# Alternating the order of two product groups in an adjacency pass, and dividing attention sums in four pieces from ScalarE copies

## What was changed

In the adjacency pass, tiles from the fifth on with an even number run the mask products first and the support products second; odd ones keep support first. At a chunk end ScalarE copies `t_O` and `t_D` to SBUF after the first exponential of the next chunk, and the next chunk's first value products wait for these copies. VectorE divides in pieces of one block of 128 columns, one per task group, from the second step of the next chunk on. The projection comes one step later, and so do the routing tasks.

```diff
                         pe.wait_ge(s_mask, b.n + 1)
-                        support(b, nb)
-                        edges(b, first, nb)
+                        if b.n % 2:
+                            support(b, nb)
+                            edges(b, first, nb).then_inc(s_free, 1)
+                        else:
+                            edges(b, first, nb)
+                            support(b, nb).then_inc(s_free, 1)
...
-        tasks[first[c + 1] + 1][2].append(("proj", c))
+        tasks[first[c + 1] + 2][2].append(("proj", c))
...
-        tasks[first[EARLY] + 3 + c][2].append(("turn", c))
-    tasks[first[EARLY] + 9][0].append(("logits", 0))
-    tasks[first[EARLY] + 17][0].append(("rank", 0))
+        tasks[first[EARLY] + 4 + c][2].append(("turn", c))
+    tasks[first[EARLY] + 10][0].append(("logits", 0))
+    tasks[first[EARLY] + 18][0].append(("rank", 0))
...
-                    pe.wait_ge(s_os, c + 1)
+                    pe.wait_ge(s_os, QCH[c][0] + QCH[c][1])
...
                 if c and n == first[c]:
-                    pe.wait_ge(s_os, c)
+                    pe.wait_ge(s_copy, 2 * c)
...
+            def copied(c):
+                w = width[c]
+                a.wait_ge(s_pv, first[c + 1])
+                if c:
+                    a.wait_ge(s_m, number["proj", c - 1] + 1)
+                    a.wait_ge(s_os, QCH[c][0])
+                a.copy(os_[:, 0:w], O[:, 0:w]).then_inc(s_copy, 1)
+                a.copy(rec[:, 0:w], D[:, 0:w]).then_inc(s_copy, 1)
...
+                if c and n == first[c]:
+                    copied(c - 1)
...
-            def divide(c):
-                w = width[c]
-                v.wait_ge(s_pv, first[c + 1])
-                v.reciprocal(rec[:, 0:w], D[:, 0:w]).then_inc(s_rec, 1)
-                v.wait_ge(s_rec, c + 1)
-                v.tensor_tensor(os_[:, 0:w], O[:, 0:w], rec[:, 0:w], ALU.mult).then_inc(s_os, 1)
+            def divide(b):
+                c, part = b // 4, slice(b % 4 * P, (b % 4 + 1) * P)
+                v.wait_ge(s_copy, 2 * c + 2)
+                v.reciprocal(rec[:, part], rec[:, part]).then_inc(s_rec, 1)
+                v.wait_ge(s_rec, b + 1)
+                v.tensor_tensor(os_[:, part], os_[:, part], rec[:, part], ALU.mult).then_inc(s_os, 1)
...
-                    if g == 2 and c and n == first[c]:
-                        divide(c - 1)
+                    part = 3 * (n - first[c]) + g - 3
+                    if c and 0 <= part < 4:
+                        divide(4 * (c - 1) + part)
...
-            divide(len(QCH) - 1)
+            for b in range(QCH[-1][0], NB):
+                divide(b)
```

More of the change, by code:

```diff
@@ L325, in edges @@
                                           start=b.start, stop=False, skip_group_check=True, tile_position=(0, r))
-                m.then_inc(s_free, 1)
+                return m
             pe.wait_ge(T["s_c"], 16 * 7)
@@ L1422, in attention_program @@
         NR, two = tile("NR", [P, 2, BANK], BF16), T["two"]
-        s_in, s_zero, s_s, s_e, s_pv, s_os, s_rec, s_m, s_mr, s_dve, s_nm, s_sq = map(
-            sem, ("in", "zero", "s", "e", "pv", "os", "rec", "m", "mr", "dve", "nm", "sq"))
+        s_in, s_zero, s_s, s_e, s_pv, s_copy, s_os, s_rec, s_m, s_mr, s_dve, s_nm, s_sq = map(
+            sem, ("in", "zero", "s", "e", "pv", "copy", "os", "rec", "m", "mr", "dve", "nm", "sq"))
         block = ctx.enter_context(nc.Block())
@@ L1577, in _ @@
                              scale=float(HD) ** -0.5).then_inc(s_e, 1)
+                if c and n == first[c]:
+                    copied(c - 1)
                 b0, nb = SHARES[0]
-                if n == first[EARLY] + 1:
+                if n == first[EARLY] + 2:
                     a.wait_ge(s_sq, EARLY)
@@ L1582, in _ @@
                                  scale=1.0 / C).then_inc(E["s_rt"], 1)
-                if n == first[EARLY] + 10:
+                if n == first[EARLY] + 11:
                     a.wait_ge(E["s_ex"], 1)
                     a.activation(E["pr"][:, 0:nb, :], E["pr"][:, 0:nb, :], ACT.Exp).then_inc(E["s_exd"], 1)
+            copied(len(QCH) - 1)
         @block.vector
@@ L1658, in _ @@
             for n, (c, kb, i) in enumerate(steps):
-                k = n - first[EARLY] - 2
+                k = n - first[EARLY] - 3
                 if k == 0:
@@ L1670, in _ @@
                 for g in range(3):
-                    if g == 2 and c and n == first[c]:
-                        divide(c - 1)
+                    part = 3 * (n - first[c]) + g - 3
+                    if c and 0 <= part < 4:
+                        divide(4 * (c - 1) + part)
                     for what in tasks[n][g]:
                         task(what)
-                if n >= first[EARLY] + 17:
+                if n >= first[EARLY] + 18:
                     next(second, None)
                     next(second, None)
-                elif n >= first[EARLY] + 9:
+                elif n >= first[EARLY] + 10:
                     next(first_half, None)
-            divide(len(QCH) - 1)
+            for b in range(QCH[-1][0], NB):
+                divide(b)
             for what in closing:
```

## The computation

```python
# graph part
node_support = node_adj_norm @ h                       # "support" products, f32
hp = (node_adj > 0).astype(hW.dtype) @ hW              # mask products; the kernel
hm = (node_adj < 0).astype(hW.dtype) @ hW              # multiplies the masks by hW @ a
...
# transformer part, 4 heads of 32, causal over 3327 positions
scores = jnp.einsum('bhtd,bhsd->bhts', q, k) / jnp.sqrt(jnp.float32(HD))
scores = jnp.where(causal[None, None], scores, jnp.float32(-1e+30))
att = jax.nn.softmax(scores, axis=-1)
y = jnp.einsum('bhts,bhsd->bhtd', att, v)
x = x + y @ wo.T
# then RMS norm, a router over 8 experts (top 2) and the experts
```

## Where the time went without the edit

| what | value |
|---|---|
| timed runs | 1633.92 median, 1633.31 to 1635.62 |
| profiled execution: its time, its span | 1634.63, 1632.8 |
| TensorE busy | 1444.3 (88%) |
| VectorE busy | 1070.2 (66%) |
| ScalarE busy | 657.4 (40%) |
| stretch 144 to 237 (second sweep) | TensorE 88.32, VectorE 53.01, granted clock 0.96 |
| stretch 1000 to 1432 (attention) | TensorE 394.69, VectorE 270.69, ScalarE 163.73, granted clock 0.96 |
| ScalarE copy of 128x512 f32 out of PSUM (line 303) | 587 ns median |
| last reciprocal and product (256 columns) | 1.76 and 0.42, starting at 1427.97 and 1429.76 |

### One profiled run, no edit

The page is one execution under the profiler, slowest core; times in us unless marked ns, Lnnn a source line. Parts: engine busy times, 40 slices in busy tenths (PEclk is TensorE's granted clock), DMA queues, the critical chain, the costliest instruction groups (busy, mean ns, idle before and its releaser), DMA issues. The chain is left out here.

```text
span 1632.8 us, 23250 instructions
## 1 busy us (share of the span) xinstructions
PE 1444.3 (88%) x9630; PEld 711.1 (44%) x9630; DVE 1070.2 (66%) x1487; ACT 657.4 (40%) x585; POOL 101.5 (6%) x109
## 2 busy tenths in 40 slices
PE   4898996879999999999895788898999999989992
PEld 4343346434444444444343343333333333467772
DVE  5555543688888888888277867778676665035654
ACT  3000000477767767767155211343434444533330
POOL 0000000000000000000000000000000003500256
PEclk9899997989999999999896859999999999989996
DMA  4576740242232232220101234000000002111233
GB/s 161 182 248 190 242 137 1 84 149 107 84 110 99 84 118 91 84 84 0 44 0 54 77 90 155 2 2 2 2 1 2 2 1 62 41 52 52 71 84 102
DMA packets 58586, 128.67 MB, mean 79 GB/s; under 512 B 6853, under 2 KB 43757, under 8 KB 54765
## 3 DMA queue, kind: packets, MB, share of 16 engines
q1 hardware_dynamic: 55149, 120.31, 22.3%
q0 software_dynamic: 3328, 6.82, 1.4%
HBM read 109.52 MB, written 13.76 MB: 76 GB/s over the span
## 5 line engine op out<-in xcount | busy, mean ns | idle before, releaser
L646 PE MATMUL m_G<-room,m_hw 128*128 128x512 f32 (+1 forms) x1092 | 442.5, 565 | 6.4 <-DVE room L588 6.4
L646 PEld LDWEIGHTS m_G<-room,m_hw 128*128 128x128 f32 x1092 | 208.5, 191 | 242.4 <-issue 225.7
L1616 DVE TENSOR_REDUCE t_pm<-t_M 128x1 f32<-128x512 f32 (+3 forms) x392 | 232.6, 631 | 108.2 <-PE t_M L1468 71.8
L1576 ACT ACTIVATE t_pt<-t_S 128x2048 f32<-128x2048 f32 (+1 forms) x110 | 168.5, 1532 | 298.3 <-PE t_S L1521 182.4
L313 PE MATMUL a_ps<-a_at,H 128*128 128x512 f32 (+1 forms) x364 | 165.8, 598 | 10.8 <-DVE a_mm L263 10.8
L1468 PE MATMUL t_M<-KA,QA 96*32 96x512 bf16 (+3 forms) x1568 | 140.9, 383 | 33.2 <-DVE t_pm L1616 27.3
L588 DVE TENSOR_TENSOR room<-room 128x3328 f32<-128x3328 f32 x42 | 150.8, 3619 | 6.9 <-ACT room L616 4.2
L582 DVE TENSOR_SCALAR room<-NM,Ecol 128x3328 f32<-128x3328 f32 x52 | 101.6, 1953 | 65.9 <-PE m_G L646 64.1
L1468 PEld LDWEIGHTS t_M<-KA,QA 96*32 96x32 bf16 x1568 | 39.7, 97 | 171.5 <-DVE t_pm L1616 146.5
L1515 PE MATMUL t_S<-Q,K 32*128 32x512 f32 (+3 forms) x880 | 109.3, 567 | 3.0 <-ACT t_pt L1576 0.4
L313 PEld LDWEIGHTS a_ps<-a_at,H 128*128 128x128 f32 x364 | 67.9, 197 | 97.7 <-issue 80.6
(11 more groups left out here) (289 smaller groups left out, 1758.8 us busy)
## 6 DMA issues: line engine op xcount, KB each, us to landing
a_at<-in_adjT SPq DMA_DIRECT2D x26, 896.0 KB, 4.8
room<-in_adjT SPq DMA_DIRECT2D x14, 1664.0 KB, 6.6
a_at<-in_adjT SPq DMA_DIRECT2D x26, 768.0 KB, 4.3
XR<-in_adjT SPq DMA_DIRECT2D x6, 1664.0 KB, 7.1
H<-in_adjT SPq DMA_DIRECT2D x6, 1664.0 KB, 7.0
e_xt<-xtable SPq DMA_DIRECT2D x15, 256.0 KB, 3.0
ytable<-e_y SPq DMA_DIRECT2D x15, 256.0 KB, 2.4
q_cs<-in_rope SPq DMA_DIRECT2D x1, 3328.0 KB, 11.0
```

The lines of the kernel that those rows point to most:

```text
L646: m = pe.matmul(G[:, k, 0:w], hw[:, b % 2, h * C:(h + 1) * C], ys[n % NY][:, c0:c0 + w], start=(n == 0), stop=(n == HEADS * NB - 1), skip_ ...
L1576: a.activation(pt[:, n % 2, :, col:w], S[:, :, col:w], ACT.Exp, scale=float(HD) ** -0.5).then_inc(s_e, 1)
L1616: v.tensor_reduce(pm[:, kc, h, s:s + 1], bank[:, 0:w], AX, ALU.max).then_inc(s_mr, 1)
```

## Forecast, written ahead of the run

The prediction took TensorE to bound both the adjacency pass and the chunk ends. It summed 1633.9 - 6 (seams) - 14 (stops) + 1.2 (last division) = 1615 and predicted 1615.5 us, 8 in 10 between 1608 and 1625.

## Measured

New time over old: 0.9902, so faster.

The changed kernel takes 1618.0 us (median, 1616.6 to 1619.07) against 1633.62 for the kernel before in the same comparison: ratio 0.9902, 95% interval 0.9887 to 0.9917, so 13.6 to 18.5 us less, about 16. The profiled span is 1615.5 us.

What follows compares the result with a forecast made beforehand.

Steps and rivals of the forecast that it cites:

- Fewer seams in the adjacency pass: Adjacency pass: alternating order halves the changes between support and mask products for 48 tiles, 7.7 us at most, 6 counted.
- The stops at chunk ends: Attention chunk ends: TensorE's stops and value products' waits for the quotient total 18 us; 4 left for small stops, 14 gained.
- the premise that VectorE's pieces fit between its row maxima: Chunk ends: a TensorE step of 8 us covers seven maxima of 0.65 us and three pieces of roughly 1.1 us.
- Copies and split: Chunk ends: two ScalarE copies of about 0.59 us free the accumulators; VectorE divides in pieces of roughly 1.1 us.
- The end: Very last division, exposed: copies of about 0.8 us and smaller pieces add about 1.2 us.
- the 0.5 us per chunk of the forecast: Chunk ends: VectorE's total work grows by about 0.5 us per chunk.
- The strongest way to the other side: Seams cost the same in either order, four pieces stop TensorE four times, longer end: about 1639 us; chance of slower 0.03.

## Looking back

### Why the prediction was right, and which terms were off

The forecast was 1615.5 us, 18 us less than before; the measured time is 1618.0, 16 us less. It was right in direction and in the total, while both of its main terms were off in size, and the closeness of the total is in part luck: the stops gave back much less idle time than forecast, and two things that the forecast did not hold, a higher clock and an adjacency pass without losses, made up for most of it.

**Fewer seams in the adjacency pass.** The step was: a seam between support and mask products costs up to 0.16 us, half of the seams vanish for 48 tiles, some of the gain is lost, 6 us in all. The mechanism holds. A pair of tiles took 6.32 us instead of 6.62, and the second sweep ended 7.4 us sooner. With the alternating order alone the kernel took 1623.2 against 1633.3 us (5.7 to 12.9 less); with the mask products first in every tile, which keeps the number of seams, it took 1632.3, no difference. So the number of seams is the cause, and no discount was due: 48 x 0.15 = 7.2 us fits the 7.4. Why a seam costs 0.15 us, by the change of tiles or of number type, stays open.

**The stops at chunk ends.** The step was: TensorE stands still for 18 us at six chunk ends, 14 of them come back, 1.2 us are lost at the very end, 12.8 net. This was mis-sized. Attention got 9.5 us shorter in the trace (439.2 to 429.7 us), where 12.8 were forecast, and with the adjacency order put back the changed kernel took 1622.9 us, 7.7 to 13.6 less than before. What failed is the premise that VectorE's pieces fit between its row maxima: a TensorE step of 8 us was to cover seven maxima of 0.65 us and three pieces of 1.1. Once a chunk is under way, steps on 512 columns start only 4.0 to 4.7 us apart (kernel after, 1111 to 1147 us), and the two that take the pieces at the fourth end last 5.75 and 7.09 us, stretched by the waits. There VectorE was busy 10.57 of 11 us after the change and TensorE 8.55: a piece costs 0.94 + 0.29 us, four of them (4.9 us) come on top of ten maxima (6.4), and the row-max buffer has only two banks. The long stops turned into small ones of 0.3 to 1.1 us; the waits for row maxima fell by only 3.8 us (22.0 to 18.2), and TensorE's total idle time by 4.6 (38.5 to 33.9). With the adjacency order put back and the 26 reciprocals left out, the kernel took 1603.3 us, about 18 us less than with them, for 24.6 us of VectorE work. A chunk end is still paced by VectorE, which the forecast did not see.

**What the forecast had left out** partly made up for that: the clock. Before the change, at the fourth end, behind a stop of about 3 us TensorE's granted clock fell to 1.2 GHz for some microseconds, and eight value products took 1.93 us instead of 1.03. Over the attention the lost clock, (1 - granted clock) x time, went from 15.3 to 8.8 us, and TensorE's busy time for the same products from 400.8 to 395.8. By the Trainium skill, "TensorE: Matmul & The Clock Gate", section "HAM oscillation — how this bites in real kernels", long idle gaps throttle TensorE so that the work behind them starts cold; at five of the six ends of the kernel before the rows agree. Not every part of it is certain: two other traces whose attention code is that of the kernel before had this stretch at 436.6 us, with 13.7 and 14.0 us of lost clock and 398.4 us busy. So the change is worth 6.8 to 9.5 us there, by which trace it is compared with: 4.3 to 4.6 of it less idling, 2.6 to 5.0 shorter busy time.

**Copies and split.** The forecast let the copies free the accumulators and the split shorten VectorE's holds. Both are needed (all of these runs have the adjacency order of before). With ScalarE's copies and one undivided division the kernel took 1635.1 us, against 1633.3 before, since VectorE waits 1.2 us for the copies and the stop grows from 3.0 to 4.1 us. With no copies and the pieces two by two, at the old place and one task group later, it took 1640.2 against 1631.6, since the next value products then wait 15.9 us for the last piece. Together, as in the change, copies and split gave 10.

**The end.** Forecast: 1.2 us more at the very last division. The projection waits 3.4 us there instead of 2.4, so 1.0. The wait of the projection at the chunk end before it (2.5 us), where the steps have only 256 columns and the four pieces don't fit, was not forecast. VectorE's work grew more than the 0.5 us per chunk of the forecast: four pieces take 4 x 1.23 = 4.9 us, the undivided division took 3.35 + 0.69 = 4.0.

**The strongest way to the other side**, that seams cost the same in any order and four pieces stop TensorE four times, fails in its first half, by the run with the alternating order alone, and is partly right in its second: there are more stops, 49 for 35, but small ones.

The main cause of the measured outcome, then: about 7 us from halving the seams between full-array and tiled products in the adjacency pass, and 7 to 9.5 us at the chunk ends from replacing stops of 2.5 to 3.6 us by stops of at most 1.1 us before row maxima. With only the one part or the other of the change, the kernel took 5.7 to 12.9 and 7.7 to 13.6 us less than before. About half or more of the gain at the chunk ends is less idling (4.3 to 4.6 us), the rest products that run at the full clock more of the time (2.6 to 5.0 us).

### What to carry to other kernels

When two kinds of product alternate on a busy TensorE, compare the step from start to start with the columns' own time: what is left over is the seams, and running two of a kind together halves their number (0.15 us per tile here). A long VectorE instruction that stops TensorE can cost the slow clock behind the stop too; here splitting it helped only with the buffers it reads set free first, and freeing them helped only with the split. Before counting on gaps of VectorE, add up its work in exactly the steps that the pieces go to, not over the whole stage.

### What was not expected of the hardware

Stops of TensorE of 2.5 to 3.6 us were followed at five of six chunk ends by a granted clock of 0.50 for part or all of the next 5 to 6 us (0.50 to 0.67 as their mean), and at one end, the third, after 3.02 us, by none: the window from 1107 to 1112 has 1.00. In the two other traces with this attention code it was the fifth end that kept its clock. Small stops did not keep the clock up in every case either: after the change, in the second and third chunk ends, the windows 1043 to 1048 and 1103 to 1107 stood at 0.66 and 0.74 with no stop above 1.1 us. In both kernels a slow stretch also lay in the sixth chunk, away from any chunk end. The three windows named here, the first of the kernel before and the others of the kernel after:

```profile
1107.00:1112.00 5.00, 4.35 (x48) 1.92 (x44) 3.34 (x8) 0.00 (x0) 0.00 (x0) 1.00 0.01 3
...
1043.00:1048.00 5.00, 4.46 (x28) 2.27 (x28) 2.46 (x4) 0.00 (x0) 0.00 (x0) 0.66 0.02 3
1103.00:1107.00 4.00, 3.92 (x37) 1.75 (x37) 2.46 (x5) 0.00 (x0) 0.00 (x0) 0.74 0.00 0
```

A reciprocal of 512 columns took 3.35 us and one of 128 columns 0.94, whether from the accumulator or from the copy (949 and 945 ns), so here four reciprocals cost 0.4 us more than the one of the block, and reading the copy saves nothing.
